# A transformer tower's last norms, moved into the block of the expert steps, with one scaling and the residual sum on TensorE

**Profiler page.** How to read it: one execution, slowest core, us unless ns; L and a number is a source line. 1 busy time by engine, 2 the same in 40 slices (tenths; PEclk the granted TensorE clock), 3 DMA queues, 4 the chain that set the end, 5 groups by cost and what they waited for, 6 DMA issues and landing times. The chain is left out here.

```text
span 1940.8 us, 27858 instructions
## 1 busy us (share of the span) xinstructions
PE 1611.5 (83%) x8676; PEld 1116.5 (58%) x8677; DVE 865.4 (45%) x2069; ACT 815.4 (42%) x1767; POOL 372.6 (19%) x346
## 2 busy tenths in 40 slices
PE   5778888988987988997997988728999999999900
PEld 4656554554554554554553433217999999999900
DVE  4124375466566566566676677340111101101158
ACT  1343436545455545555555446402333333333302
POOL 1012111101301301301302120241222122122234
PEclk8989999998998998998997879858999999999955
DMA  6102322122222222212121321185666666666453
GB/s 169 44 22 76 81 74 68 50 75 70 68 72 78 63 72 78 64 61 56 53 77 55 98 80 46 35 294 166 182 177 186 185 173 186 189 173 183 114 173 97
DMA packets 113997, 206.93 MB, mean 107 GB/s; under 512 B 17232, under 2 KB 65616, under 8 KB 113904
## 3 DMA queue, kind: packets, MB, share of 16 engines
q1 hardware_dynamic: 97440, 176.69, 29.0%
q0 software_dynamic: 16464, 29.08, 7.3%
HBM read 154.59 MB, written 50.59 MB: 106 GB/s over the span
## 5 line engine op out<-in xcount | busy, mean ns | idle before, releaser
L794 DVE TENSOR_REDUCE mx<-ps 128x1 f32<-128x512 f32 x512 | 329.2, 684 | 224.6 <-PE ps L482 221.9
L661 ACT ACTIVATE probs<-ps 128x512 f32<-128x512 f32 x512 | 277.7, 596 | 202.1 <-PE ps L490 195.0
L1144 PEld LDWEIGHTS ps<-xTe,w 128*128 128x128 f32 x2304 | 270.8, 193 | 5.4 <-issue 1.8
L1144 PE MATMUL ps<-xTe,w 128*128 128x128 f32 x2304 | 271.5, 276 | 1.2 <-ACT xTe L1168 1.2
L1154 PE MATMUL ps<-w,heT 128*128 x1152 | 260.5, 379 | 0.0
L1197 DVE TENSOR_TENSOR ye<-ps,b 128x256 f32<-128x256 f32 x72 | 30.6, 425 | 480.5 <-PE ps L1154 480.5
L1154 PEld LDWEIGHTS ps<-w,heT 128*128 128x128 f32 x1152 | 213.3, 190 | 26.2
L490 PE MATMUL ps<-qst,kst 64*128 64x512 f32 x512 | 169.3, 532 | 40.5 <-ACT probs L661 40.5
L482 PE MATMUL ps<-kst,qst 64*128 64x512 f32 x512 | 160.4, 459 | 45.9 <-DVE mx L794 42.8
L1216 POOL DMA_INDIRECT x_all<-ye,xrow x72 | 112.2, 1559 | 434.7 <-DVE ye L1200 419.5
L490 PEld LDWEIGHTS ps<-qst,kst 64*128 64x128 f32 x512 | 64.1, 195 | 218.3 <-issue 122.8
(11 more groups left out here) (217 smaller groups left out, 2008.6 us busy)
## 6 DMA issues: line engine op xcount, KB each, us to landing
w<-in_L_ffn_W_dram SPq DMA_DIRECT2D x72, 1024.0 KB, 5.6
xin<-in_x_dram SPq DMA_DIRECT2D x32, 512.0 KB, 3.5
qst<-qk_parts SPq DMA_DIRECT2D x192, 64.0 KB
kst<-qk_parts SPq DMA_DIRECT2D x192, 64.0 KB
xrow<-xs SPq DMA_DIRECT2D x72, 136.0 KB
qk_parts<-qkhi SPq DMA_DIRECT2D x32, 256.0 KB, 2.1
qk_parts<-qklo SPq DMA_DIRECT2D x32, 256.0 KB, 2.2
w<-in_L_ffn_W_dram POOLq DMA_DIRECT2D x8, 1024.0 KB, 13.7
```

Of the source, the lines that this page charges most:

```text
L661: fn(probs[:, n // 4 % 2, n % 4, :], full(act, key), ACT.Exp, scale=HD ** -0.5).then_inc(drain_sem(key), 1)
L794: v.tensor_reduce(mx[:, g % 2, qt, head:head + 1], full(dve, key), AX_X, ALU.max).then_inc(drain_sem(key), 1)
L1144: ins = mm(pH[j][:, f, :], w1[:, r % WRING, kc, f * P:(f + 1) * P], xTe[j][:, kc, :], start=kc == 0, stop=kc == KC - 1)
```

**Timings so far.**

- time, median of 3: 1943.02 us (1941.86 to 1943.77)
- profiled execution: 1942.62 us, span 1940.8 us
- busy: PE, PEld, DVE, ACT, POOL: 1611.5, 1116.5, 865.4, 815.4, 372.6 us
- chain that ended last: DVE 3%, issue 1%, the rest 0% each
- 1800 to 1866 us: PE, DVE, ACT, POOL busy: 44.14, 7.64, 14.94, 13.71 us; PE clock 0.85
- 1875 to 1941 us: PE, DVE, ACT, POOL busy: 0.00, 57.08, 16.48, 29.25 us; PE clock 0.50
- in the last block, per quad: ACT L1348 2.07 us; POOL L1291 2.34 us, a second L1312 0.17 us
- in the last block, end of the last quad's moments: 1933.3 us

**Reference program.**

```python
h3 = h                                    # input of the block, after the third norm
x1 = _layernorm(h3 + attn_out, g1, be1)
h = gelu(einsum('bsd,edf->bsef', x1, W1) + b1)
y = einsum('bsef,efd->bsed', h, W2) + b2
moe_out = einsum('bse,bsed->bsd', comb, y)    # comb: the two best gates of a token
f = _layernorm(x1 + moe_out, g2, be2)         # (x - m) * rsqrt(v + EPS) * g2 + be2
out = (h3 + f - mean) / sqrt(var + 1e-5)      # plain norm of the residual sum
```

**Patch.** The last block is gone, and its work stands behind the expert steps in their block, with all 8 quads of x1 in SBUF. STEPS is 71. The h3 loads are issued in steps 1 to 4, and be2 is added to them on GpSimd in the last steps. The gains are loaded first in the block. VectorE still takes both moments and computes (x1 - m) * g2, in place. ScalarE makes a diagonal of the reciprocal deviations from the identity, TensorE computes diagonal times that plus identity times h3 in PSUM, VectorE takes its moments from PSUM, and ScalarE scales and shifts from PSUM into x1b, which is stored.

```diff
-STEPS = B * T * 2 // P + E
+STEPS = B * T * 2 // P + E - 1
...
+        LOOPS = (STEPS - 1) // RING - 1
...
-            with eng.Fori(0, STEPS // RING - 2) as it:
+            with eng.Fori(0, LOOPS) as it:
...
-            for n in range(STEPS - RING, STEPS + lag):
+            for n in range((LOOPS + 1) * RING, STEPS + lag):
...
+        def quad_ps(b):
+            return ps[:, 2 * (b % 4):2 * (b % 4) + 2, :].rearrange("p a (t d) -> p (a t) d", d=D)
... SyncE, in a step
+                if isinstance(n, int) and 1 <= n <= B // 2:
+                    c = n - 1
+                    pair = h3_all[2 * c * T:2 * (c + 1) * T].rearrange("(t p) d -> p t d", p=P)
+                    sp.dma_start(h3b[c][:], pair).then_inc(h3b_loaded[c], 16)
... SyncE
+            sp.dma_start(g2t[:], bcast(a["L1_ffn_g2"], D)).then_inc(gains_loaded, 16)
+            sp.dma_start(be2t[:], bcast(a["L1_ffn_be2"], D)).then_inc(gains_loaded, 16)
             pipeline(sp, 0, body)
+            sp.wait_ge(y_added, 16 * STEPS)
+            for b in range(B):
+                sp.dma_start(x1b[b][:], by_batch(x1_all, b)).then_inc(x1b_loaded[b], 16)
+            for b in range(B):
+                sp.wait_ge(out_ready, b + 1)
+                sp.dma_start(out[b].rearrange("(t p) d -> p t d", p=P), x1b[b][:]).then_inc(out_stored, 16)
+            sp.wait_ge(out_stored, 16 * B)
... TensorE
             pipeline(pe, 1, body)
+            for b in range(B):
+                pe.wait_ge(scales_ready, b + 1)
+                pe.wait_ge(x1_scaled, b + 1)
+                pe.wait_ge(h3_biased, b + 1)
+                if b >= 4:
+                    pe.wait_ge(out_ready, b - 3)
+                for t in range(TT):
+                    mm(quad_ps(b)[:, t, :], scales[b % 2][:, t, :], x1b[b][:, t, :], start=True, stop=False)
+                    ins = mm(quad_ps(b)[:, t, :], ident[:], h3_of(b)[:, t, :], start=False, stop=True)
+                ins.then_inc(quad_filled, 1)
... ScalarE
             pipeline(act, 0, body)
+            for q in range(B + 2):
+                if q < B:
+                    act.wait_ge(rstd2_ready[0], q + 1)
+                    if q >= 2:
+                        act.wait_ge(quad_filled, q - 1)
+                    for t in range(TT):
+                        ins = fn(scales[q % 2][:, t, :], ident[:], ACT.Copy, scale=rstd2[q][:, 0, t:t + 1])
+                    ins.then_inc(scales_ready, 1)
+                if q >= 2:
+                    b = q - 2
+                    act.wait_ge(shift2_ready, b + 1)
+                    for t in range(TT):
+                        ins = fn(x1b[b][:, t, :], quad_ps(b)[:, t, :], ACT.Identity, scale=rstd2[b][:, 1, t:t + 1], bias=shift2[b][:, t:t + 1])
+                    ins.then_inc(out_ready, 1)
... VectorE
+            dve.wait_ge(gains_loaded, 32)
+            for q in range(B + 3):
+                if q < B:
+                    dve.wait_ge(x1b_loaded[q], 16)
+                    moments(q, 0, x1b[q])
+                    for t in range(TT):
+                        ins = v.scalar_tensor_tensor(out=x1b[q][:, t, :], in0=x1b[q][:, t, :], scalar=mv2[q][:, 0, t, 0:1], in1=g2t[:],
+                                                     op0=ALU.subtract, op1=ALU.mult)
+                    ins.then_inc(x1_scaled, 1)
+                if 2 <= q < B + 2:
+                    dve.wait_ge(quad_filled, q - 1)
+                    moments(q - 2, 1, quad_ps(q - 2))
+                if q >= 3:
+                    b = q - 3
+                    dve.wait_ge(rstd2_ready[1], b + 1)
+                    v.scalar_tensor_tensor(out=shift2[b][:], in0=mv2[b][:, 1, :, 0], scalar=-1.0, in1=rstd2[b][:, 1],
+                                           op0=ALU.mult, op1=ALU.mult).then_inc(shift2_ready, 1)
... GpSimd, in a step, behind the indirect DMA
+                if isinstance(n, int) and n > (LOOPS + 1) * RING:
+                    for b in range(2 * (n - (LOOPS + 1) * RING - 1), min(B, 2 * (n - (LOOPS + 1) * RING))):
+                        pool.wait_ge(h3b_loaded[b // 2], 16)
+                        q.tensor_tensor(h3_of(b), h3_of(b), be2t[:].unsqueeze(1).to_broadcast([P, TT, D]), ALU.add
+                                        ).then_inc(h3_biased, 1)
... GpSimd
+            for b in range(B + 2):
+                if b < B:
+                    rsqrt(b, 0)
+                if b >= 2:
+                    rsqrt(b - 2, 1)
```

More of the change, by code:

```diff
@@ L1097, in ring_value, with h3_of @@
             return m * 32 + 16 * (r // WRING + 1)
+        g2t = sbuf(p2, "g2t", [P, D])
+        be2t = sbuf(p2, "be2t", [P, D])
+        half2 = sbuf(p2, "half2", [P, TT])
+        h3b = [sbuf(p2, f"h3b{c}", [P, 2 * TT, D]) for c in range(B // 2)]
+        x1b = [sbuf(p2, f"x1b{b}", [P, TT, D]) for b in range(B)]
+        stats2 = [sbuf(p2, f"stats2_{b}", [P, 2, TT, 6]) for b in range(B)]
+        mv2 = [sbuf(p2, f"mv2_{b}", [P, 2, TT, 2]) for b in range(B)]
+        ve2 = [sbuf(p2, f"ve2_{b}", [P, 2, TT]) for b in range(B)]
+        rstd2 = [sbuf(p2, f"rstd2_{b}", [P, 2, TT]) for b in range(B)]
+        shift2 = [sbuf(p2, f"shift2_{b}", [P, TT]) for b in range(B)]
+        scales = [sbuf(p2, f"scales{j}", [P, TT, P]) for j in range(2)]
+        scales_ready, x1_scaled, quad_filled = sem("scales_ready"), sem("x1_scaled"), sem("quad_filled")
+        gains_loaded, half2_ready, h3b_loaded = sem("gains_loaded"), sem("half2_ready"), sems("h3b_loaded", B // 2)
+        h3_biased, x1b_loaded = sem("h3_biased"), sems("x1b_loaded", B)
+        var2, rstd2_ready, shift2_ready = sems("var2_ready"), sems("rstd2_ready"), sem("shift2_ready")
+        out_ready, out_stored, own2 = sem("out_ready"), sem("out_stored"), sem("dve_own2")
         blk = ctx.enter_context(ExitStack())
         block2 = blk.enter_context(nc.Block())
+        def h3_of(b):
+            return h3b[b // 2][:, b % 2 * TT:(b % 2 + 1) * TT, :]
+        def quad_ps(b):
+            return ps[:, 2 * (b % 4):2 * (b % 4) + 2, :].rearrange("p a (t d) -> p (a t) d", d=D)
         pX = ps[:, 0, 0:KC * P]
@@ L1203, in _, with link, moments @@
             pipeline(dve, 1, body)
+            own = Count(own2)
+            def link(ins):
+                own.link(dve, ins)
+            def moments(j, n, src):
+                for t in range(TT):
+                    ins = v.bn_stats(stats2[j][:, n, t, :], src[:, t, :])
+                link(ins)
+                for t in range(TT):
+                    ins = v.bn_aggr(mv2[j][:, n, t, :], stats2[j][:, n, t, :])
+                link(ins)
+                v.tensor_scalar(ve2[j][:, n], mv2[j][:, n, :, 1], EPS, None, ALU.add).then_inc(var2[n], 1)
+            dve.wait_ge(gains_loaded, 32)
[3 more added lines that the diff above has]
+                    moments(q, 0, x1b[q])
+                    for t in range(TT):
+                        ins = v.scalar_tensor_tensor(out=x1b[q][:, t, :], in0=x1b[q][:, t, :], scalar=mv2[q][:, 0, t, 0:1], in1=g2t[:],
[9 more added lines that the diff above has]
+                                           op0=ALU.mult, op1=ALU.mult).then_inc(shift2_ready, 1)
         @block2.gpsimd
@@ L1217, in body @@
                                          ye[1 - j][:], None, compute_op=ALU.add).then_inc(y_added, 16)
-            pipeline(pool, 1, body)
[L1220 to L1348, removed]
-                                               scale=rstd3[j][:, 1, t:t + 1], bias=shift3[j][:, t:t + 1])
-                ins.then_inc(out_ready, 1)
+                if isinstance(n, int) and n > (LOOPS + 1) * RING:
[3 more added lines that the diff above has]
+                                        ).then_inc(h3_biased, 1)
@@ new lines, in _, with rsqrt @@
+            q.memset(half2[:], -0.5).then_inc(half2_ready, 1)
+            pool.wait_ge(gains_loaded, 32)
+            pipeline(pool, 1, body)
+            pool.wait_ge(half2_ready, 1)
+            def rsqrt(b, n):
+                pool.wait_ge(var2[n], b + 1)
+                q.tensor_tensor(rstd2[b][:, n], ve2[b][:, n], half2[:], ALU.pow).then_inc(rstd2_ready[n], 1)
+            for b in range(B + 2):
[3 more added lines that the diff above has]
+                    rsqrt(b - 2, 1)
```

**Outcome.** Faster: a run takes 1.7% less time than it did.

The changed kernel takes 1908.64 us (median of 4, 1906.37 to 1910.62) against 1942.44 us (median of 4, 1940.41 to 1943.77): ratio 0.9827, 95% interval 0.981 to 0.9844, or 33.8 us less. The forecast was 1911 us, in a range of 1901 to 1922.

What follows compares the result with a forecast made beforehand. VectorE was taken to set the pace at the kernel's end. Terms: 1943 - 23 (VectorE's stretch) - 7.2 (one step) - 3.5 (block boundary) - 1.4 (first load) + 3 (given back) = 1911 us, range 1901 to 1922.

Steps and rivals of the forecast that it cites:

- What set the end: Last stage: VectorE sets the pace at 8.8 us a quad, which falls to 5.7 us.
- The stall beside the bias: Last stage: a VectorE operation takes 1.6 instead of 0.17 us while GpSimd adds the bias of h3; this goes.
- the last bias pair delaying the last scatter: End of the expert steps: GpSimd's last bias pair, 4.7 us, delays the last scatter by some 2 us.
- VectorE's saving: Last stage, first to last moments: 73.4 us become 46, plus 4 for the last quads, so -23 us.
- TensorE off the path: Last stage: a quad's 8 products take some 3.6 us even at half clock, under VectorE's 5.7.
- The last quads: End of the last stage: 4 us added, as ScalarE writes an output before the next scales and TensorE fills the bank.
- A step: Expert steps: one step fewer saves its 7.24 us, given as -7.2, with nothing lost.
- the block boundary: Between the last scatter and the first load: the boundary goes, saving about 3.5 us.
- from there to the first moments: Start of the last stage: the first load no longer has the gains behind it, saving 1.4 us.
- The gains loaded ahead of the first rows: Start of the block: two loads ahead of the first rows cost 1 us.
- The other side: Last stage: the longer chain per quad doesn't overlap, some 13 us a quad, about 1948 us; slower was given 0.02.

**Why the prediction was right, and which steps of it missed.**

**What set the end.** The forecast said that VectorE paces the last stage, at 8.8 us for each of the eight quads of 512 tokens, and would need 5.7 once its second scaling was on TensorE and the bias of h3 on GpSimd was out of its way. It measures 5.53 us, and this is the main cause of the gain: from its first to its last moments VectorE takes 49.2 us instead of 73.5, 24.3 of the 32.6 us that the traces differ by behind the untouched part (the median fell by 33.8, from 1942.4 to 1908.6). The forecast had 23.

**Where the 24.3 us come from.** With the sum alone put back on VectorE that stretch was 57.7 us and the kernel took 1918.8 us. With the bias alone put back beside the quads it was 57.0 us and 1914.7. With both back it was 65.4 us and 1922.0. So the two together give 16.2 us, and 8.1 us are left. In the kernel before, VectorE waited 3.9 us for the second quad's x1, and its first scaling took 3.8 instead of 1.7 us beside GpSimd's addition; with sum and bias both put back neither came again. The last 2 us are not taken apart.

**The stall beside the bias.** The forecast read a VectorE operation of 1.6 instead of 0.17 us (eps added to the variances) as held by GpSimd's 2.34 us addition beside it. Shown: it is 0.17 us with the bias moved, and 1.60 us again with only the bias put back. In the trace of that run GpSimd's addition runs from 1875.81 to 1878.16 us and VectorE's short operation starts at 1876.59 and ends with it.

The Trainium skill, "SBUF — State Buffer", section "SBUF: two separate sides", has a rule for it: the port pair that VectorE and GpSimd share is an exclusive lock, held for a whole instruction, and of VectorE's operations those in a two-port mode or with two inputs from SBUF need it. The trace agrees: GpSimd's addition held VectorE's operation to its end, not by a share. In the kernel before, the first piece of a scaling, with two inputs from SBUF, took 2.65 instead of 0.47 us beside an addition that ended at 1870.05 us, though it is recorded as starting 0.03 us ahead of it (1867.69 and 1867.72). The statistics of the moments, with one input, took 1.40 us beside the addition as without it.

**The term that was mis-sized.** The forecast gave 2 us for the last bias pair delaying the last scatter; it measured 3.3 us (13.13 us from the start of the last products to the scatter, 9.83 before). It named GpSimd's own work only, at 4.7 us, and the pair took 5.2. What it left out is the same stall it had named for the quads: VectorE's weighing of the last step's result (0.35 us) took 4.47 us beside the pair, and ended at 1839.17 us, when both additions had run. The scatter must wait for that result, and followed 0.9 us later. With the pairs one step earlier the operation took 0.35 us again and the scatter went out 2.35 us earlier; with the bias wholly out of the steps, 3.3 us. The kernel with the pairs one step earlier was not faster for it (1912.3 us): its trace has 1.3 us more in VectorE's stretch, and its slower executions have no trace.

That the sum came so close has some luck in it: the scatter's delay was 1.3 us too small and VectorE's saving 1.3 us too small, and the two cancelled.

**TensorE off the path: a wrong step that did no harm.** The forecast said that the 8 products of a quad take 3.6 us even at half clock, since 16 of the same width took 3.62 us at full clock in the expert steps. But those 16 are records, and the profile has two for each product, as the group of that line before the change shows, for 72 steps of 8 products (hidden width 1024, 128 to a product; line engine op, names, count | busy us, mean ns | idle before):

```profile
L1154 PE MATMUL ps<-w,heT 128*128 x1152 | 260.5, 379 | 0.0
```

The changed kernel likewise has 64 records for its 32 products with the scales. So 3.5 us is what a quad's products take at full clock. At half clock, where two records begin 0.85 us after the last two, a quad takes 6.8 us by estimate, more than VectorE's 5.5. What kept them off the path was the clock: from 1843.8 to 1897 us TensorE was granted 0.85 of full speed, and within that 1.00 from 1856.4 to 1866 us. With the bias a step earlier, full pace came 6.0 us behind the first product of the stage and not 3.4, and VectorE waited 0.66 and 0.61 us behind slow products. At half clock throughout, the products of 8 quads would take some 55 us, an estimate from these figures, and that is more than VectorE's whole stretch of 49.2.

**The last quads.** The forecast added 4 us for them, where ScalarE writes an output before it makes the next scales. VectorE waits 1.4 and 3.4 us there, 4.8 in all. With ScalarE's order moved by one output the waits fell to 0.8 us and the stretch to 45.0 us, so the order is the cause and not the products' own time. The kernel took 1907.2 us so, which the times can't tell from 1908.6.

**The other terms.** A step is worth its period of 7.2 us. Putting the 72nd step back cost only 5.4 us in the median (1914.0; 6.2 if each is set against the kernel before that ran beside it) and 5.9 in the trace, since it also freed the last scatter from the bias, 2.8 us, and VectorE's stretch was 1.5 us longer by waits for TensorE. From the last scatter to the first load it is 3.7 us less (forecast 3.5, for the block boundary), and from there to the first moments 1.1 us less (1.4). Both are read from the traces; no run put either back. The gains loaded ahead of the first rows were to cost 1 us. The expert steps' first products begin 1.8 us later, and 1.1 of that came back in the products behind them, which leaves 0.8 net.

**The other side.** The fear was that power, scales, products and output would run one behind the other, 13 us a quad and 34 us in all, for 1948 us. That sum was wrong: the other terms save 9 us, and 1943 + 34 - 9 is 1968. The chain didn't run so: VectorE takes the moments of the sum of quad q-2 after the scaling of quad q, and the chain fits into that distance.

**What to carry to other kernels.**

Find the engine that paces a stage, write its time for one round as a sum of its own operations, and strike out what moves away: here 8.76 less a scaling and a stall gives 5.7, and 5.53 was measured. Before you price an operation by rows of the profile, check how many rows the program's own count makes: 16 rows were 8 products here, and the price was off by two. When work moves beside another stage, look there for the same contention it caused where it was, above all beside the last, serial steps. And a chain through several engines that hides in the middle of a loop shows at its end: check in what order an engine serves the next round and the last one.

**What the runs showed that I had not expected.**

- VectorE's operation beside two GpSimd additions in a row waited for both: 4.47 us, from 1834.70 to 1839.17 us, while the two ran from 1833.81 to 1839.01 us. It did not get in between them. The second is recorded from 1836.1 us on, ahead of the first one's recorded end at 1836.7.
- The full clock came at different times behind the same products. In the changed kernel TensorE stood at 0.50 when the last stage began and at 1.00 between 1856.4 and 1866 us; with the bias a step earlier the matching stretch, 1857.5 to 1867 us, had 0.89.
- The part ahead of the change, with the same instructions, ended anywhere from 1283.2 to 1289.7 us into the span, which hides differences of some 3 us between single executions. Stretches of the trace behind it show them.
